# Fused transformer block on eight cores: the first four steps become programs of their own

## The edit

The four first steps (-2, -1, 0 and 1) get a function each on ScalarE, VectorE, TensorE and GpSimd, with a hand-written order. In the first, the scale chain of the q, k and v weights and all bias products go ahead of the transposes. In the next, the keys of batch 0 are sent ahead of the load of w2, and w2 is cut after the first of the attention weights. In steps 0 and 1 banks 6 and 7 and banks 4 and 5 serve as a third and a fourth slot, and the maxima of the next batch stand between the pieces of the batch's own work. GpSimd waits for the end of a normalisation before it goes on. The program of SyncE changes in one place for all steps: q is sent as soon as two of the five q and k groups are done, the keys when all are. The cuts of w1 move from steps 0 and 1 (six and four of them) to four and six.

```diff
-        slot = [ps[:, 0:2, :], ps[:, 2:4, :]]
+        slot = [ps[:, 0:2, :], ps[:, 2:4, :], ps[:, 6:8, :], ps[:, 4:6, :]]
...
             def spread_qk_whole(e, keys):
-                sp.wait_ge(qk_lo.sem, qk_lo.at(e))
+                sp.wait_ge(qk_lo.sem, qk_lo.at(e, 2))
                 sp.wait_ge(max_done.sem, max_done.at(e - 1))
                 sp.wait_ge(st_done[0].sem, st_done[0].at(e - 1))
                 spread_whole(sp, q4, [src[:, 0:2, :] for src in (qk_h, qk_h, qk_l)], spread[0])
+                sp.wait_ge(qk_lo.sem, qk_lo.at(e))
                 if keys:
                     spread_keys_whole(sp)
...
         @block.gpsimd
+            def after_norm(k, e):
+                pool.wait_ge(ln_done[k].sem, ln_done[k].at(e))
+            def step_second():
+                out_lo(0, 0)
+                cut_w1(0)
+                cut_w1(1)
+                rstd(1, 0)
+                after_norm(1, 0)
+                add_bias(0, 1)
+                cut_w1(2)
+                cut_w1(3)
+                rstd(0, 2)
+                after_norm(0, 2)
+                add_bias(1, 0)
...
         @block.scalar
+            def step_first():
+                tab = ring(streams_of(-1), before_of(-1))
+                spread_first_keys(0)
+                load_w2()
+                cut_attn(0)
+                cut_w2()
+                for n in range(1, 4):
+                    cut_attn(n)
+                max_row(0, 0, flat[tab["mt", 0][0]])
+                exps1(0, 0, tab["st", 0][0])
+                tr_hi_part(0, 1, ps_t0)
...
         @block.tensor
+            def step_load():
+                bias_qkv()
+                scales_turn(0)
+                transposes(0, 0, ps_t0)
+                scales_repeat(0)
+                bias_q2()
+            def step_first():
+                on, tab = streams_of(-1), ring(streams_of(-1), before_of(-1))
+                for m in range(5):
+                    qk(m, 0, on)
+                bias_attn()
+                pe.wait_ge(qk_lo.sem, qk_lo.at(0))
+                scales_turn(1)
+                scales_repeat(1)
+                for n in range(NT):
+                    maxima1(n, 0, take(tab, ("max", n), -1))
+                max_turn(0, 0, flat[take(tab, ("mt", 0), -1)])
+                values(0, take(tab, ("v", 0), -1))
+                scores1(0, 0, take(tab, ("st", 0), -1))
+                normalised_input(-1)
+            def step_second():
...
+                attention(0)
+                scales_turn(2)
+                kv2(0, take(tab, ("kv2", 0), 0))
+                scales_repeat(2)
+                spread_rec(0, 0, take(tab, ("rb", 0), 0))
+                maxima(0, 1, 2, 3)
+                out_proj(0, 0, 2)
+                maxima(4, 5)
+                transposes(1, 0, flat[2])
+                maxima(6, 7)
+                q2(0, 3)
+                maxima(8, 9)
+                max_turn(0, 1, flat[take(tab, ("mt", 0), 0)])
+                values(1, take(tab, ("v", 0), 0))
+                scores1(0, 1, take(tab, ("st", 0), 0))
+                normalised_input(0)
+            def step_third():
...
+                attention(1)
+                kv2(1, take(tab, ("kv2", 0), 1))
+                values2(NG - 1, 0, take_pv(1, NG - 1, 1, on, bank_of))
+                spread_rec(0, 1, take(tab, ("rb", 0), 1))
+                maxima(0)
+                spread_rec(1, 0, take(tab, ("rb", 1), 1))
+                maxima(1)
+                out_proj(0, 1, 2)
+                maxima(2, 3)
+                out_proj(1, 0, 3)
+                maxima(4)
+                transposes(1, 1, flat[2])
+                maxima(5)
+                q2(1, 2)
+                maxima(6)
+                transposes(2, 0, flat[3])
+                maxima(7, 8, 9)
...
         @block.vector
+            def step_first():
+                tab = ring(streams_of(-1), before_of(-1))
+                tr_lo_part(0, 0, ps_t0)
+                low_qkv(0)
+                low_qkv(1)
+                plain_max(L_KV2, raw_kv2, MX_KV2)
+                qk_parts(0, 0)
...
+                attn_bias_rows()
+                low_qkv(2)
+                scales_of_attn()
+                for n in range(NT):
+                    reduce1(n, 0, tab["max", n][0])
+                phase_b_constants()
+                layer_norm(0, 1)
+                w1_maxima(0, 3)
+                normalise(0, 1, -1)
+                copy_values(0, tab["v", 0][0])
```

More of the change, by code:

```diff
@@ L294, in ring @@
             for ago, streams in ((1, before), (0, active)):
[L295 to L296 removed]
+                place = slots - 1
+                for name, stream, ev, k, *at in units_of(streams):
+                    if stream not in streams:
+                        continue
+                    place = at[0] if at else (place + 1) % slots
                     if ago == 0:
[L298 to L299 removed]
+                        table[name] = (place, last.get(place))
+                    last[place] = (ev, STREAM_STEP[stream] - ago, k)
             return table
@@ L530, in ones_of_v, with cut_attn @@
                 nc.gpsimd.memset(v1[:], 1.0).then_inc(v_ones.sem, 1)
[L532 to L537, removed]
+            def cut_attn(n):
+                raw, high, low, _ = ATTN[n]
+                pool.wait_ge(attn_hi.sem, attn_hi.at(0, n + 1))
+                nc.gpsimd.tensor_tensor(low[:].rearrange("p s c -> p (s c)"), raw,
+                                        high[:].rearrange("p s c -> p (s c)"), ALU.subtract).then_inc(attn_lo.sem, 1)
             def cut_w1(c):
@@ L643, in step @@
                     tile(m)
-                    if m == 8 and NORM1 in on and not early_norm(on):
+                    if m == 8 and NORM1 in on:
                         rstd(0, i + 2)
@@ L657, in tail_step @@
                     ff_lo(m, i - 2)
[L659 to L662, removed]
+            step_load()
+            step_first()
+            step_second()
+            step_third()
+            for i in range(2, B):
                 step(i)
@@ L703, in cut_w2, with cut_attn @@
                     nc.scalar.activation(w2_h[:, a:b, :], raw_w2[:, a:b, :], ACT.Copy).then_inc(w2_hi.sem, 1)
[L705 to L717, removed]
+            def cut_attn(n):
+                raw, high, _, scale = ATTN[n]
+                if n == 0:
+                    act.wait_ge(scales_ready[1].sem, scales_ready[1].at(0))
+                if scale is None:
+                    for s in range(3):
+                        last = nc.scalar.activation(raw[:, s * D:(s + 1) * D], raw[:, s * D:(s + 1) * D], ACT.Copy,
+                                                    scale=gs[:, 1, s:s + 1])
+                else:
+                    last = nc.scalar.activation(raw, raw, ACT.Copy, scale=sc[:, scale:scale + 1])
+                last.then_inc(attn_scaled.sem, 1)
+                act.wait_ge(attn_scaled.sem, attn_scaled.at(0, n + 1))
+                nc.scalar.activation(high[:].rearrange("p s c -> p (s c)"), raw, ACT.Copy).then_inc(attn_hi.sem, 1)
             def cut_w1(c):
@@ L837, in step, with step_load, step_third @@
                         exps2(g, i - 1, tab["st2", g][0], on)
-                if i == -1:
-                    cut_w2()
-                    cut_attn()
+            def step_load():
+                act.wait_ge(filled.sem, filled.at(0))
+                load_table(ACT.Exp, exp_table, 0)
+                tr_hi_part(0, 0, ps_t0)
+                cut_qkv()
+            def step_first():
+                tab = ring(streams_of(-1), before_of(-1))
+                spread_first_keys(0)
+                load_w2()
+                cut_attn(0)
+                cut_w2()
+                for n in range(1, 4):
+                    cut_attn(n)
+                max_row(0, 0, flat[tab["mt", 0][0]])
+                exps1(0, 0, tab["st", 0][0])
+                tr_hi_part(0, 1, ps_t0)
+            def step_second():
+                tab = ring(streams_of(0), before_of(0))
+                exps(0)
+                k2_hi_part(0, tab["kv2", 0][0])
+                out_hi_part(0, 0)
+                cut_w1(0)
+                cut_w1(1)
+                tr_hi_part(1, 0, flat[2])
+                cut_w1(2)
+                cut_w1(3)
+                q2_hi_part(0, 3)
+                max_row(0, 1, flat[tab["mt", 0][0]])
+                load_table(ACT.Exp, exp_table, 1)
+                exps1(0, 1, tab["st", 0][0])
+                tr_hi_part(0, 2, ps_t0)
+            def step_third():
+                tab = ring(streams_of(1), before_of(1))
+                exps(1)
+                k2_hi_part(1, tab["kv2", 0][0])
+                out_hi_part(0, 1)
+                out_hi_part(1, 0)
+                cut_w1(4)
+                cut_w1(5)
+                tr_hi_part(1, 1, flat[2])
+                cut_w1(6)
+                q2_hi_part(1, 2)
+                cut_w1(7)
+                tr_hi_part(2, 0, flat[3])
+                cut_w1(8)
+                cut_w1(9)
```

(174 more changed lines are left out.)

214 lines of the change are left out of this document (78 added, 136 removed).

## The computation

```python
B, N, D, H, DH, J, CTX = 64, 256, 320, 20, 16, 77, 192

h1 = _ln(x, n1_g, n1_b)
x = _attn(h1, h1, q1, k1, v1, o1_w, o1_b, heads) + x            # self attention
h2 = _ln(x, n2_g, n2_b)
x = _attn(h2, context, q2, k2, v2, o2_w, o2_b, heads) + x       # attention to 77 context rows
h3 = _ln(x, n3_g, n3_b)
proj = h3 @ ff_w1 + ff_b1                                        # 320 -> 2560
a, g = jnp.split(proj, 2, axis=-1)
ff = a * jax.nn.gelu(g, approximate=False) @ ff_w2 + ff_b2       # 1280 -> 320
return ff + x

def _attn(x, ctx, wq, wk, wv, wo, bo, heads):
    q, k, v = heads_of(x @ wq), heads_of(ctx @ wk), heads_of(ctx @ wv)
    a = softmax(q @ k.T * dh ** (-0.5))
    return merge(a @ v) @ wo + bo
```

## The kernel as it stood

| | |
|---|---|
| time, median of 3 runs | 761.43 us (761.35 to 762.22) |
| time of the profiled execution | 763.97 us |
| its span, slowest core (core 4) | 762.4 us |
| spans of the cores | 755.7 to 762.4 us |
| mean granted TensorE clock | 0.886 to 0.895 |
| TensorE busy | 600.1 us (79%) |
| VectorE busy | 488.4 us (64%) |
| ScalarE busy | 309.8 us (41%) |
| GpSimd busy | 185.4 us (24%) |

### Its profile

One profiled execution on the slowest core, in us unless ns is written; L12 is line 12 of the kernel. 1 busy time (PEld: TensorE's weight loads), 2 busy tenths in 40 slices (PEclk: granted clock), 3 DMA queues, 4 the chain that ended last, 5 costly groups with the idle time before them and its releaser, 6 DMA issues.

```text
span 762.4 us, 17094 instructions; the slowest of 8 cores (755.7 to 762.4 us)
## 1 busy us (share of the span) xinstructions
PE 600.1 (79%) x5754; PEld 421.9 (55%) x5754; DVE 488.4 (64%) x1017; ACT 309.8 (41%) x449; POOL 185.4 (24%) x189
## 2 busy tenths in 40 slices
PE   0675853585548999889889988898889888986887
PEld 0552431342324577467746774677467636874776
DVE  3749856548674679577957794778578645551521
ACT  0306602463226523743464346434643563335222
POOL 4009004401330133014301330133023202320322
PEclk9985855678767999999989998999999978999899
DMA  8740030104000401040104010401040111000100
GB/s 235 254 137 20 23 82 18 31 3 103 20 27 6 93 14 49 20 95 18 42 19 99 24 32 20 101 22 32 27 96 14 37 24 32 27 18 3 22 19 17
DMA packets 35891, 37.69 MB, mean 49 GB/s; under 512 B 10728, under 2 KB 31760, under 8 KB 35296
## 3 DMA queue, kind: packets, MB, share of 16 engines
q1 hardware_dynamic: 33408, 26.94, 14.4%
q10 hardware_dynamic: 2400, 9.67, 4.0%
HBM read 14.21 MB, written 2.62 MB: 22 GB/s over the span
## 4 chain that ended last, share of the span: by engine, by line
PE 58%; DVE 17%; issue 8%; ACT 6%; DMA 5%; SPq 4%; ACTq 1%; POOL 1%; DVEq 1%; POOLq 0%
PE ps L981 32%; PE ps L1207 7%; PE ps L1110 6%; DVE m_q L1677 4%; SPq L395 3%; PE ps L1073 2%; PE ps L974 2%; ACT probs L788 2%; PE ps L1032 2%; PE ps L1054 2%; DMA probs<-in_v 2%; PE ps L1084 1%; DMA den<-o_raw 1%; PE ps L920 1%; DMA k<-qk_h 1%
## 5 line engine op out<-in xcount | busy, mean ns | idle before, releaser
L981 PE MATMUL ps<-ah,w 128*128 128x256 f16 x960 | 156.5, 277 | 4.2 <-DVE ah L1602 2.3
L601 POOL TENSOR_TENSOR ff_l<-ff_g,ff_h 128x256 fp32r<-128x256 f32 x80 | 60.7, 758 | 325.2 <-ACT ff_h L824 324.9
L981 PEld LDWEIGHTS ps<-ah,w 128*128 128x128 f16 x960 | 95.2, 99 | 26.3 <-issue 13.2
L788 ACT ACTIVATE probs<-ps,sc 128x1024 f32<-128x1024 f32 x80 | 85.7, 1111 | 48.9 <-PE ps L1073 48.5
L1677 DVE TENSOR_REDUCE m_q<-ps 128x4 f32<-128x1024 f32 x80 | 94.3, 1215 | 7.4 <-PE ps L1032 7.3
L981 PE MATMUL ps<-al,w 128*128 128x256 f16 x320 | 88.5, 276 | 0.0
L814 ACT ACTIVATE ff_g<-ps,cvec,sc 128x256 f32<-128x256 f32 x80 | 45.1, 564 | 98.6 <-PE ps L981 96.4
L824 ACT ACTIVATE ff_h<-ff_g 128x256 fp32r<-128x256 f32 x80 | 33.4, 418 | 99.6 <-DVE ff_g L1728 91.7
L1728 DVE SCALAR_TENSOR_TENSOR ff_g<-ps,cvec,ff_g 128x256 f32<-128x256 f32 x80 | 38.5, 481 | 54.9 <-ACT ff_g L814 52.4
L1032 PE MATMUL ps<-k,q 63*128 63x256 f16 x320 | 34.6, 311 | 42.6 <-DVE m_q L1677 25.4
L1207 PE MATMUL ps<-w_h,ff_h 128*128 128x320 f32 x160 | 56.3, 352 | 10.3 <-POOL ff_l L601 10.3
(11 more groups left out here) (179 smaller groups left out, 1257.1 us busy)
## 6 DMA issues: line engine op xcount, KB each, us to landing
w<-in_w ACTq DMA_DIRECT2D x3, 1152.0 KB, 24.8
o_c<-o_raw SPq DMA_DIRECT2D x16, 192.0 KB, 3.7
x_in<-in_x SPq DMA_DIRECT2D x8, 320.0 KB, 3.0
out<-late SPq DMA_DIRECT2D x8, 320.0 KB, 2.2
q<-qk_h SPq DMA_DIRECT2D x16, 128.0 KB, 2.1
o_c<-o_raw SPq DMA_DIRECT2D x16, 128.0 KB, 3.7
q<-q_h SPq DMA_DIRECT2D x16, 128.0 KB, 2.1
k<-qk_h SPq DMA_DIRECT2D x14, 128.0 KB, 2.3
```

The lines of the kernel that those rows point to most:

```text
L601: nc.gpsimd.tensor_tensor(ff_l[:, m % 2], ff_g[:, m % 2], ff_h[:, m % 2].bitcast(f32), ALU.subtract).then_inc(ffl_done.sem, 1)
L788: nc.scalar.activation(probs[:, T % NP, :], flat[s][:, :], ACT.Exp, scale=sc[:, E1:E1 + 1]).then_inc(exp_done[0].sem, 1)
L981: last = mm(dst, lhs, rhs, start=(n == 0), stop=(n == len(pairs) - 1))
```

## On the chip

Run time went down by 3.8%.

The time fell from 761.82 us (median of 8 runs, 761.21 to 762.86) to 732.67 us (8 runs, 731.23 to 734.19). The ratio is 0.9617, interval 0.9604 to 0.9629: 29.2 us less.

The account below looks back on a forecast made before the run. In the first 230 us no engine is full; one chain across in-order engines sets the time. Gains 14 + 13 + 9 + 6 = 42 us, less about 8, leave 34: 727 us predicted, 80% between 712 and 742.

Parts of the forecast that it names:

- Step 0: Batch 0's normalising and transposes behind batch 1's maxima: maxima as filler, transposes on an own slot, GpSimd kept off; 13 us gained.
- Step -1: From q and k of batch 0 to its score reductions: keys sent first, reductions start near 47 us; 14 us gained.
- its way to a slower kernel: Chain waits behind w1 or w2 cuts before row maxima and reciprocal roots; three steps grow 2 to 3 us each; 768 us, 0.02.
- Step 1: Chain from waiting for maxima at 187.99 us to the transposes at 207.97: same order gives 9 us, limited by VectorE's work.
- Later steps: q transfers leave earlier, no longer in front of the denominators; of TensorE's 8.4 us wait for reciprocals, 6 us taken back.
- The discount: Taken off the summed gains: new waits in the fixed orders and a lower granted clock where TensorE is sparse keep about 8 us.

## Looking back

### Why the prediction was right or wrong

The prediction was 727 us with a range of 712 to 742, and 732.67 us was measured. The direction and the range held; two terms and one reason did not. A step below runs from ScalarE's first reading of one batch's first transposes to that of the next batch's, between medians of eight cores.

**The main cause.** All of the 29 us arise before step 2: 9.0 us up to the end of step -1, 14.4 in step 0, 7.2 in step 1. The largest single piece that was shown is where ScalarE's and GpSimd's cuts of w1 stand. Before, GpSimd ran a cut, an add and a cut right beside VectorE's normalisation, and four instructions that take 1.2 us alone took 5.0. With the cuts back at their old places and the waits of GpSimd gone, all else new, step 0 went from 58.6 to 65.4 us, step 1 from 74.1 to 77.2, and the kernel from 732.67 to 739.56 us (6.2 us by the ratios, 4.1 to 8.3). That is 9.9 of the 21.6 us of these two steps, or 9.0 if the steps are taken core by core. The stretched normalisation itself (4.9 us for 1.2) is 3.6 us of what came back in step 0; part of the rest is ScalarE waiting for a cut of GpSimd in front of its exponentials (3.3 and 1.05 us). The other parts that were undone singly gave back less: the maxima of step 0 in their old order 2.9 us of it, the pieces of step 0 on the same two PSUM slots as the maxima 2.2, and leaving out the four waits of GpSimd for the end of a normalisation 1.7 in step 0 and 1.0 in step 1.

**Step 0, forecast 13 us, measured 14.4: right size, wrong reason.** The prediction gave the gain first to the maxima placed as filler, and last to GpSimd kept off VectorE, of which it said that the first piece took twice as long. It was the whole normalisation that took four times as long, twice in the step (5.0 and 5.6 us for 1.2), and VectorE's busy time there fell by 8.0 us. Filler moved out from in front of one piece lands in front of a later one: with the old order the second transposes came 7.3 us later and the rest of the step was 4.4 us shorter.

**Step -1, forecast 14 us, measured 9.0.** The forecast placed the first reduction of scores at 47 us, and it started at 46.03 (61.03 before): 15 us sooner. The keys, sent ahead of the load of w2, landed in 1.9 to 2.2 us, for 5.7 to 9.2 us behind it. The term failed behind the reductions. VectorE got from their end to the start of the next batch's normalisation in 4.1 us before (72.36 to 76.47) and needs 9.7 now (57.35 to 67.06). The maxima of w1 now stand in front of it (2.7 us), and after them VectorE idles 2.15 us for the reciprocal root, which GpSimd reaches only at 66.19 after 17 us of cuts and an add without a gap. So the step gained what GpSimd's run gained: it began 8.8 us sooner (49.05 for 57.81 us). The prediction had named this wait, as its way to a slower kernel, but took nothing for it from the term. With w2 loaded ahead of the keys again the reductions came 5.9 us later and the step lost only 2.2 us, so the keys have slack; GpSimd's run began at the same place and took 17.2 us, so it does not wait for w2.

**Step 1, forecast 9 us, measured 7.2.** Near enough in size; 3.1 of it came back with the old cuts, and with them the first normalisation of the step took 4.9 us, as before, for 1.2. So again less of it is order than was said.

**Later steps, forecast 6 us, measured none** (step 2 grew by 1.1 us, and the stretch from step 2 to step 6 took 297.7 us for 296.5). The step that failed took the wait of TensorE for the reciprocals as a wait for the transfer of the denominators, and that for a wait on the queue of SyncE. The queue did come free sooner, but VectorE comes to these reciprocals behind products of its own that wait for ScalarE, and it had idled for the transfer only 1.8 us in sixteen reciprocals. Undoing the early q left step 2 at 74.9 us (75.2 with it).

**The discount** of 8 us was meant for new waits and a lower clock. The terms summed to 42 us and the steps gave 29.5, so 12.5 us were missing, and 7.1 of them are the term of the later steps, which no new wait took away. That the discount covered most of the shortfall, and the sum came within 6 us, is therefore partly luck. The wait for the reciprocal root behind GpSimd's cuts was a new wait such as the discount was for. A lower clock showed only in step 2, where seven of eight cores were granted 0.93 for 0.96 to 0.98 and the step took 1.1 us more. Over the whole kernel the mean granted clock rose from between 0.886 and 0.895 to between 0.898 and 0.921.

**What stays open.** The pieces undone singly make 6.8 + 2.9 + 2.2 us of step 0's 14.4, and whether they add was not tried. With the old order of maxima the residual still came 39.6 us into the step against 42.7 before, so it may be that about 3 us belong to the earlier context product and reciprocals, which were never undone alone. In step 1 some 4 us are not assigned. In step -1 neither the earlier scale chain nor the new order of the cuts of w2 and of the attention weights was undone, so what moved GpSimd's start by 8.8 us is read from the traces and not shown by a run.

### What to carry to other kernels

Before reordering a chain, compare the duration of one and the same instruction across stages: where it takes 0.4 us in one and 1.7 in another, look for an instruction of GpSimd beside it. Here putting the cuts back where they ran beside it cost step 0 6.8 us, and putting the filler back cost it 2.9. Filler in front of a piece costs only what it does not save later in the same step, so price it over the whole step. Where the profile's chain names a transfer, check whether the engine behind it was free when the transfer landed. A transfer sent earlier gains nothing until it is shown that the engine which takes its result is idle for it.

### What the runs showed of the hardware that was not expected

The cores of one run end far apart although they do the same work, and the granted clock goes with it: 718.6 us at 0.921 on core 1 of the kernel after, 728.1 at 0.900 on core 0.

```profile
core 0: 728.1 us, clock 0.900
core 1: 718.6 us, clock 0.921
```

Up to the fourth batch's first transposes the eight cores lie within 4.1 us of each other, so the rest comes in the dense steps. In the first of them (step 2) seven cores granted 0.93 took 75.1 to 75.3 us and one granted 0.99 took 72.8, for the same work. The slowest core makes the time, and runs of one kernel scatter by several us, while undoing only the early q left the medians of steps -1, 0 and 1 within 0.2 us of the changed kernel's.

A short instruction of VectorE beside GpSimd can last as long as GpSimd's, whatever its own size. In the kernel before, one of 128x3 elements took 2.81 us beside a cut of GpSimd of 2.89 (57.91 to 60.72, and 57.81 to 60.70), and 0.23 after the change, where no cut runs beside it.
